# Expert tiles added to the residual in DRAM by the scattering DMA

### Which function is being tuned?

```python
logits = x_flat @ gate_w.T
probs = jax.nn.softmax(logits / TEMPERATURE, axis=-1)
topk_probs, topk_idx = jax.lax.top_k(probs, TOPK)          # TOPK = 2 of 8 experts
hidden = jax.nn.relu(jnp.einsum('th,ehf->tef', x_flat, w1) + b1[None])
all_out = jnp.einsum('tef,efh->teh', hidden, w2) + b2[None]
gathered = jnp.take_along_axis(all_out, topk_idx[:, :, None], axis=1)
y_flat = jnp.sum(gathered * topk_probs[:, :, None], axis=1)
...
x = x + _L0_ffn_ref(_layernorm(x, axis=-1), ...)
```

### What does the change do?

The residual is stored to `acc`, a scratch tensor of 4,096 rows and 128 more for filler rows. Each scatter of a tile adds its rows to those rows of `acc`, in the DMA, instead of writing rows of its own. Both rows of one token now go to the same address, so each scatter first waits until the one before has landed, and the first scatters wait for the stores of the residual. Filler rows, which were dropped by the bounds check, are added to the 128 more rows. The load of the residual, the loads of the two rows and the sums on VectorE are gone; at the end eight DMAs copy `acc` from DRAM to the output in DRAM.

```diff
-    ys = nc.dram_tensor("ys_scratch", [2 * TOKENS, P], F32, kind="Internal").ap()
-    x2s = nc.dram_tensor("x2_scratch", [CHUNKS, P, NB, P], F32, kind="Internal").ap()
+    acc = nc.dram_tensor("acc_scratch", [TOKENS + P, P], F32, kind="Internal").ap()
+    acc_v = acc[0:TOKENS, :].rearrange("(c b p) d -> c p b d", c=CHUNKS, b=NB)
+    out_rows = out.rearrange("n p d -> (n p) d")
...
+            sp.dma_start(acc[TOKENS:TOKENS + P, :], pad_rows[:, 0:P]).then_inc(dummy_in, 16)
...
-                sp.dma_start(x2s[c], x2[:, c % 2, :, :]).then_inc(x2_out[c % 2], 16)
+                sp.dma_start(acc_v[c], x2[:, c % 2, :, :]).then_inc(x2_out[c % 2], 16)
...
-            def residual_back(c):
...
-                sp.dma_start(sums[c], x2s[c]).then_inc(x2_back, 16)
...
-            for c in range(len(pick_in)):
-                sp.dma_start(picks[c], ys_v[c]).then_inc(pick_in[c], 16)
             for c in range(CHUNKS):
-                sp.wait_ge(fin_sum, 2 * c + 2)
-                if c + len(pick_in) < CHUNKS:
-                    sp.dma_start(picks[c + len(pick_in)], ys_v[c + len(pick_in)]).then_inc(pick_in[c % len(pick_in)], 16)
-                sp.dma_start(out_v[c], sums[c]).then_inc(out_done, 16)
+                rows = slice(c * TOK, (c + 1) * TOK)
+                sp.dma_start(out_rows[rows, :], acc[rows, :]).then_inc(out_done, 16)
...
-            pool.iota(dest_rows[:, :, :, :], [[2 * TOK, CHUNKS], [1, 2], [2, NB]], base=0,
-                      channel_multiplier=2 * NB)
+            pool.iota(dest_rows[:, :, :, :], [[TOK, CHUNKS], [0, 2], [P, NB]], base=0,
+                      channel_multiplier=1)
...
             def put(t):
                 pool.wait_ge(y_ready, t + 1)
+                if t in (0, EARLY):
+                    if t == 0:
+                        pool.wait_ge(dummy_in, 32)
+                    for i in range(2):
+                        pool.wait_ge(x2_out[i], 16 * (EARLY_CHUNKS if t == 0 else CHUNKS) // 2)
+                if t:
+                    sem, k = nth(y_out, t - 1)
+                    pool.wait_ge(sem, 16 * k)
                 pool.indirect_dma_start(
-                    ys, bass.IndirectOffsetOnAxis(xt[:, t % XT_RING, DEST:DEST + 1].bitcast(U32), 0),
+                    acc, bass.IndirectOffsetOnAxis(xt[:, t % XT_RING, DEST:DEST + 1].bitcast(U32), 0),
                     yt[:, t % YT_RING, :], None,
-                    bounds_check=2 * TOKENS - 1, oob_is_err=False).then_inc(y_out[t % YT_RING], 16)
+                    bounds_check=TOKENS + P - 1, compute_op=ALU.add).then_inc(y_out[t % YT_RING], 16)
...
-            dve.wait_ge(x2_back, 16 * CHUNKS)
-            for c in range(CHUNKS):
-                sem, k = nth(pick_in, c)
-                dve.wait_ge(sem, 16 * k)
-                dve.tensor_tensor(sums[c], sums[c], picks[c][:, :, 0, :], ALU.add).then_inc(fin_sum, 1)
-                dve.wait_ge(fin_sum, 2 * c + 1)
-                dve.tensor_tensor(sums[c], sums[c], picks[c][:, :, 1, :], ALU.add).then_inc(fin_sum, 1)
```

More of the change, by code:

```diff
@@ L38 @@
 ROWS = DUMMY + P
-NOWHERE = 1 << 20
 TILES = (2 * TOKENS + EXPERTS * (P - 1)) // P
@@ L140, in decoder_layer @@
     ctx_v = ctx_in.rearrange("(c b) p d -> c p b d", b=NB)
-    out_v = out.rearrange("(c b) p d -> c p b d", b=NB)
     xs = nc.dram_tensor("xs_scratch", [ROWS, RW], F32, kind="Internal").ap()
-    ys = nc.dram_tensor("ys_scratch", [2 * TOKENS, P], F32, kind="Internal").ap()
-    x2s = nc.dram_tensor("x2_scratch", [CHUNKS, P, NB, P], F32, kind="Internal").ap()
-    ys_v = ys.rearrange("(c p b i) d -> c p b i d", c=CHUNKS, b=NB, i=2)
+    acc = nc.dram_tensor("acc_scratch", [TOKENS + P, P], F32, kind="Internal").ap()
+    acc_v = acc[0:TOKENS, :].rearrange("(c b p) d -> c p b d", c=CHUNKS, b=NB)
+    out_rows = out.rearrange("n p d -> (n p) d")
     with ExitStack() as stack:
@@ L283, in decoder_layer @@
             "p (r n) -> p r n", r=YT_RING)
[L286 to L289, removed]
         def pb(name):
@@ L343, in decoder_layer @@
             "fx_ps fxh fxl sel_ready up_ps u_ready hT_ps hh_ready hl_ready dn_ps yb_ready y_ready")
-        x2_back, fin_sum, out_done = sems("x2_back fin_sum out_done")
-        pick_in = sems("pick_in0 pick_in1 pick_in2 pick_in3")
+        out_done = sems("out_done")[0]
         block = stack.enter_context(nc.Block())
@@ L495, in load_tile @@
                     sp.wait_ge(pads_in, 16 * EXPERTS)
-                    sp.wait_ge(dummy_in, 16)
+                    sp.wait_ge(dummy_in, 32)
                 row = sp.value_load(tab_ri[0:1, t:t + 1], min_val=0, max_val=DUMMY)
@@ L538, in _ @@
                     pad(e)
-                if 0 <= (c := s - S0 - 30) < CHUNKS:
-                    residual_back(c)
             for i in range(YT_RING):
                 sp.wait_ge(y_out[i], 16 * ((TILES - 1 - i) // YT_RING + 1))
-            for c in range(len(pick_in)):
-                sp.dma_start(picks[c], ys_v[c]).then_inc(pick_in[c], 16)
             for c in range(CHUNKS):
-                sp.wait_ge(fin_sum, 2 * c + 2)
-                if c + len(pick_in) < CHUNKS:
-                    sp.dma_start(picks[c + len(pick_in)], ys_v[c + len(pick_in)]).then_inc(pick_in[c % len(pick_in)], 16)
-                sp.dma_start(out_v[c], sums[c]).then_inc(out_done, 16)
+                rows = slice(c * TOK, (c + 1) * TOK)
+                sp.dma_start(out_rows[rows, :], acc[rows, :]).then_inc(out_done, 16)
             sp.wait_ge(out_done, 16 * CHUNKS)
@@ L566, in _ @@
                       allow_small_or_imprecise_dtypes=True)
-            pool.memset(pad_rows[:, DEST:DEST + 1].bitcast(I32), NOWHERE)
+            pool.iota(pad_rows[:, DEST:DEST + 1].bitcast(I32), [[0, 1]], base=TOKENS, channel_multiplier=1)
             pool.iota(expert_no[:, :], [[1, EXPERTS]], base=0, channel_multiplier=0,
```

### Where does the old version spend its time?

How to read it: one execution, slowest core, us unless ns; L and a number is a source line. 1 busy time by engine, 2 the same in 40 slices (tenths; PEclk the granted TensorE clock), 3 DMA queues, 4 the chain that set the end, 5 groups by cost and what they waited for, 6 DMA issues and landing times.

```text
span 590.5 us, 12696 instructions
## 1 busy us (share of the span) xinstructions
PE 495.0 (84%) x3684; PEld 371.3 (63%) x3684; DVE 338.3 (57%) x1013; ACT 312.7 (53%) x729; POOL 341.9 (58%) x437
## 2 busy tenths in 40 slices
PE   4365999999999999989988898979599999899930
PEld 2243766666666766756654587867487787778720
DVE  7535466587887877786594454563144444344426
ACT  4364566576767676463433255644265656456510
POOL 7807354545777777475686358557455555455520
PEclk9886799899999999999796599997799999899975
DMA  5642737566573745555111122111135311111129
GB/s 171 117 111 59 113 71 140 104 111 103 139 139 104 152 104 102 111 91 112 47 52 47 33 61 63 39 50 37 50 75 139 103 46 43 35 42 44 32 107 322
DMA packets 51267, 53.47 MB, mean 91 GB/s; under 512 B 7473, under 2 KB 35788, under 8 KB 51177
## 3 DMA queue, kind: packets, MB, share of 16 engines
q1 hardware_dynamic: 46880, 44.19, 34.2%
q0 software_dynamic: 4320, 8.47, 4.9%
HBM read 20.04 MB, written 13.71 MB: 57 GB/s over the span
## 4 chain that ended last, share of the span: by engine, by line
PE 52%; DVE 16%; DMA 10%; SPq 8%; issue 7%; ACT 6%; POOL 1%; ACTq 0%; POOLq 0%; DVEq 0%
PE pO L1483 7%; PE pT L1472 6%; SPq L464 5%; PE pS L1461 5%; PE pO L1488 5%; DMA Qst<-mT 5%; PE pT L1376 4%; PE pO L1391 3%; PE pS L1356 3%; PE pS L1462 3%; PE pS L1464 3%; PE pS L1463 3%; DVE mx L966 3%; PE pA L1288 2%; PE pA L1278 2%
## 5 line engine op out<-in xcount | busy, mean ns | idle before, releaser
L590 POOL TENSOR_SCALAR_AFFINE_SELECT PT<-PT 128x512 f32<-128x512 f32 x128 | 82.0, 641 | 89.3 <-ACT PT L815 87.9
L815 ACT ACTIVATE PT<-pT 128x512 f32<-128x512 f32 x128 | 76.4, 597 | 107.0 <-PE pT L1376 104.1
L672 POOL DMA_INDIRECT ys_scratch<-Vst,Qst x71 | 73.3, 1033 | 93.0 <-DVE Vst L1171 85.7
L966 DVE TENSOR_REDUCE mx<-pS 128x4 f32<-128x512 f32 x128 | 86.8, 687 | 49.0 <-PE pS L1356 48.1
L1376 PEld LDWEIGHTS pT<-Qst,Kbd 100*128 100x128 f32 x512 | 81.0, 202 | 14.2 <-DMA Qst<-mT 6.4
L1376 PE MATMUL pT<-Qst,Kbd 100*128 100x128 f32 x512 | 77.8, 277 | 4.5 <-DMA Qst<-mT 4.5
L1171 DVE SCALAR_TENSOR_TENSOR Vst<-pO,Qst,xnT 128x128 f32<-128x128 f32 x71 | 24.9, 351 | 97.2 <-ACT xnT L864 97.0
L617 POOL DMA_INDIRECT xs_scratch<-x3d,slot_i x64 | 65.5, 1023 | 13.8 <-issue 11.8
L1356 PE MATMUL pS<-Kbd,Qst 128*128 128x512 f32 x128 | 67.1, 527 | 1.7 <-DMA Qst<-ql 1.7
L854 ACT ACTIVATE PT<-pS 128x512 f32<-128x512 f32 x71 | 42.5, 599 | 47.6 <-PE pS L1464 47.6
L1161 DVE TENSOR_TENSOR Kbd<-pT,Kbd 128x512 fp32r<-128x512 f32 x71 | 49.1, 692 | 26.4 <-ACT Kbd L709 26.2
(11 more groups left out here) (196 smaller groups left out, 959.1 us busy)
## 6 DMA issues: line engine op xcount, KB each, us to landing
Kbd<-Kst SPq DMA_DIRECT2D x128, 48.0 KB
Qst<-xs_scratch SPq DMA_DIRECT2D x71, 65.0 KB, 1.9
Kst<-kh SPq DMA_DIRECT2D x16, 256.0 KB
Qst<-qh SPq DMA_DIRECT2D x16, 256.0 KB
X<-in_x_dram SPq DMA_DIRECT2D x8, 256.0 KB, 3.0
C<-in_ctx_dram SPq DMA_DIRECT2D x8, 256.0 KB, 2.9
w1s<-in_L_ffn_w_dram SPq DMA_DIRECT2D x8, 256.0 KB, 3.3
w2s<-in_L_ffn_w_dram SPq DMA_DIRECT2D x8, 256.0 KB, 3.7
```

What stands on the lines that cost most here:

```text
L590: pool.affine_select(out=v, in_=v, compare_op=ALU.is_ge, fill=0.0, base=0, pattern=[[0, HPG], [1, P]], channel_multiplier=-1).then_inc(kee ...
L672: pool.indirect_dma_start(ys, bass.IndirectOffsetOnAxis(xt[:, t % XT_RING, DEST:DEST + 1].bitcast(U32), 0), yt[:, t % YT_RING, :], None, b ...
L815: act.activation(PT[:, n % PT_RING, :], pT[n % 2][:, :], ACT.Exp, scale=SCALE_X).then_inc(exp_done, 1)
L966: dve.tensor_reduce(mx[:, k % 2, :, b], tiles(pS[n % 2]), AX_X, ALU.max).then_inc(max_done, 1)
```

### How long did it take before?

| what | before |
|---|---|
| median time of 3 runs | 586.42 us (584.72 to 589.35) |
| the profiled execution: time / span | 592.23 us / 590.5 us |
| busy TensorE / VectorE / ScalarE / GpSimd | 84% / 57% / 53% / 58% |
| chain that ended last: TensorE / VectorE / DMA | 52% / 16% / 10% |
| first and last start of a scatter of expert rows | 344.2 us / 568.1 us |

### What happened to the run time?

The kernel now needs 11.6% more time.

The changed kernel takes 656.88 us (median of 4 runs, 651.42 to 669.04) where the kernel before takes 587.88 us (584.72 to 595.79). The ratio is 1.116, with a 95% interval of 1.105 to 1.128: it is slower by a ninth. Medians here are of all runs of a kernel, while the ratios leave out the runs in which the core was in a slower state with a lower granted clock, so that a ratio is not quite that of its two medians.

A forecast was written before the change was run, and what follows sets the result against it. It took TensorE's pace to bound the kernel ahead of the last scatter, and pick-up, sums and stores behind it. 586.4 us less about 9.5 for the tail, plus 1 for waits, gave 578 us, range 573 to 607.

The forecast's parts named there:

- The tail: Behind the last scatter, 20.3 us of pick-up, sums and stores become a 9 to 13 us copy, gaining 7 to 11 us.
- The step of 2.94 us leaves about 0.6 us for the read of the old rows, the addition and the wake-up: Late expert tiles: a plain scatter lands after 2.3 us, so waiting for the one before should hardly show.
- I leave 1 us for single waits: Between scatters: 1 us in all added for single waits on the shorter steps of 2.65 us.
- I expect the accumulating scatter to land within about 2.8 us: Expert-tile scatters: landing within about 2.8 us, against 2.3 us for a plain one, so the order hardly shows.
- The other side: Last 47 steps: landing after 3.4 us makes steps 3.5 us, 26 us in all, about 603 us; slower by over 1% 0.38.

### Why was the prediction wrong?

The main cause of the slowdown is the loop that the order makes out of the scatters: each adding scatter lands 3.3 us after its start, the next one starts 0.8 us after the landing, and so the expert tiles go in steps of 4.1 us, from the start of one scatter to the start of the next, where TensorE's pace had been 2.94 us. In the profiled executions the 70 steps grew by 75.3 us, from 223.9 to 299.2 us. When the scatters went in turn to two tables, so that each waited only for the one two tiles before, the last 47 steps fell from 4.18 to 3.18 us and all 70 to 243.7 us, and the kernel took 1.9% more than before in place of 11.6%; the instruction, the landing and the tail were the same. (The second table was left out of the output.)

Point by point:

- The tail, forecast to gain 7 to 11 us, gained 9.3 us (22.4 to 13.1 us from the start of the last scatter to the end), and the copy from DRAM to DRAM took 9.8 us, within the 9 to 13 us of the estimate. This term was right.
- "The step of 2.94 us leaves about 0.6 us for the read of the old rows, the addition and the wake-up" is the step that failed. It set the landing of 2.3 us against the step and took the wake-up, which lies between a landing and the next scatter's start, for almost nothing: a landing of 2.8 us was to fit into 2.94 us, and one of 3.4 us to make a step of 3.5 us, which leaves 0.1 us for it. It is 0.8 us. The trace of before had shown it: VectorE finished the last tile at 567.32 us (566.97 plus 0.35 us), and the scatter that waited for it started at 568.09 us, 0.77 us later (start, us; idle before):

```profile
566.97 0.35 DVE L1171 SCALAR_TENSOR_TENSOR Vst<-pO,Qst,xnT 128x128 f32<-128x128 f32 x1 [1.27 <-ACT xnT L864]
568.09 0.97 POOL L672 DMA_INDIRECT ys_scratch<-Vst,Qst  x1 [1.68 <-DVE Vst L1171]
```

  With it a plain scatter in order makes a step of 2.3 plus 0.8, 3.1 us, which is already over 2.94 us. With the order put alone into the kernel before, its scatters still plain, the usual step was 3.17 us: there was no room to forecast into.
- "I leave 1 us for single waits" was too little as well. With the order alone the last 47 steps had a mean of 3.44 us, mostly because a scatter that lands late (one after 2.98 us made a step of 3.8 us) holds up everything behind it: 0.27 us a step over the usual one, some 13 us in all. Landings of up to 4.1 us stood in the view of before, where no scatter waited for them.
- "I expect the accumulating scatter to land within about 2.8 us": it landed after 3.3 us. Of the 1.0 us more, 0.54 us is GpSimd's own instruction (1.05 to 1.59 us), and the rest, 0.46 us, lies behind it (2.3 less 1.05 is 1.25 us; 3.3 less 1.59 is 1.71 us). That the adding would lengthen GpSimd's part was not thought of. With adding scatters into rows of their own and no order the 70 steps grew by 19.2 us, though no landing was waited for; this cost, too, had been priced at nothing.
- Together the two cost more than the sum of each alone. The order alone cost 24.1 us in the steps, the adding alone 19.2 us, both together 75.3 us. Without the order a longer landing is hidden; with it, the landing is part of every step, because the loop is already slower than TensorE: from 2.3 to 3.3 us of landing the usual step went from 3.17 to 4.1 us.
- The other side was named with the right mechanism, a late landing in a loop, but with a step of 3.5 us in the last 47 steps (26 us). It was 4.18 us there, and the earlier steps, for which it had put nothing, grew as well: the first 22 from 3.42 us (344.21 to 419.47) to 4.21 us (343.16 to 435.84).

Why the order has to be there: the Trainium skill, page "DMA: Bandwidth & Descriptors", section "Two DMAs through the same engine are not ordered", says that only the completion semaphore orders two DMAs, and its "Rules for kernel authors" add that a write which lands between an accumulating DMA's read and its write is lost. No run here shows that, since scatters that add to the same rows were never let go unordered. The same page of the Trainium skill, in "Anatomy of one DMA — SWDGE (gpsimd) path", gives a DMA from GpSimd about 2.0 us plus its bytes at 436 GB/s, most of it the receipt of the write; for 64 KB that makes an estimate of 2.15 us. The plain scatter here lands after 2.3 us, which agrees with the sum, though 1.05 us of it is GpSimd's own instruction; the adding one, 3.3 us, lies above it.

### What carries over to other kernels?

A chain of DMAs in which each waits for the one before costs its landing plus the time from that landing to the start of the next on its engine, each time; compare that sum, and not the landing, with the pace of the work that it must keep up with, and read the second term from any wait of that engine in the trace. A serial step that adds in memory is to be kept out of a loop per tile unless it clears the pace with room for single late landings; two tables used in turn took 55 of 75 us of the loss away here, not counting the work of bringing the second one into the output, but adding still asked for more of GpSimd's time than plain writing. Before a tail of 20 us is shortened, ask what the 71 steps ahead of it pay for it.

### What did the runs show of the hardware that was not expected?

- An adding scatter of 128 rows of 512 bytes is cut into more packets than a plain one. The queue's line on the page (packets, MB, share of 16 engines) reads after:

```profile
q0 software_dynamic: 12272, 8.92, 10.4%
```

  Before it was 4,320 packets and 8.47 MB, for 71 scatters of tiles and 64 of tokens: 32 packets each, if all had the same. The 7,952 packets more make 112 more for each of the 71 scatters, 144 in place of 32. The adding is the reason and not the filler rows, which make the 0.45 MB more: with the adding alone, where the filler rows were dropped, the line reads 12,272 packets and 8.47 MB.

- GpSimd's choice of a tile's expert row, a plain operation on 128x128, shows 1.16 us in place of 0.63 us when it directly follows an adding scatter (in the kernel with the choice put ahead of the scatter, choices that did not directly follow one took about 0.65 us); its record starts 1.1 us after the scatter's start in both kernels, inside the record of the adding scatter. The 0.53 us is about what the adding scatter itself takes longer, so the two records probably show the same time twice; no run took them apart.

- One DMA that set 4.2 MB of DRAM to zero in the attention part took 16.1 us from issue to landing, and the first expert tile came 12.1 us later. The zeroes of the second of two tables, 2.1 MB, were cheaper spread out: with 33 DMAs of 64 KB, one in each step of that part, the kernel took 602.06 us where it took 609.45 us with one large DMA (beside 593.08 and 590.33 us of before, on two chips), and the first scatter started at 344.4 us against 343.2 us in the changed kernel, which sets nothing to zero there. How a large DMA holds the kernel up was not followed.
